# Window attention on 8 cores: one score group over both row halves, key masks on GpSimd, two banks per instruction, fp32 output product

## The diff under test

- Scores: one loop over the windows, in it both head pairs, so that neighbouring matmuls use different row halves and banks; one signal for all 16 matmuls in place of two.
- The values get the key bank in place of a score bank; the statistics columns move to the query bank.
- Keys: ScalarE copies them once (k_t), and GpSimd makes the two masked copies.
- The transposes of a strip come one step later, after the projections of a later strip; the probabilities have two buffers.
- Table, maximum, exponential, sum, reciprocal, division and the copy of the transposes handle both banks or all heads in one instruction; the subtraction stays at one per head pair.
- The output product is one plain fp32 matmul; the high and low parts of outputs and weights go.

```diff
-        v_bank, y_bank = score_banks[:, HP_ORDER[1], :], pt_banks[:, HP_ORDER[0], :]
-        stat_cols = k_bank[:, TOK:TOK + 2]
+        v_bank, y_bank = k_bank, pt_banks[:, HP_ORDER[0], :]
+        stat_cols = q_bank[:, TOK:TOK + 2]
...
-            def normalise_probs(st, k):
-
-                hp = HP_ORDER[k]
-                pool.wait_ge(sums_inverted, st.n * 2 + k + 1)
-                heads = probs[:, 2 * hp:2 * hp + 2].rearrange("p h j k -> p (h j) k")[:, :, 0:N]
-                inv = inv_sums[:, 2 * hp:2 * hp + 2, :]
-                inv = bass.AP(inv.tensor, inv.offset, [inv.ap[0], [1, 2 * PAIRS], [0, N]])
+            def mask_keys(st):
+
+                pool.wait_ge(k_copied, st.n + 1)
+                at_least(pool, scores_done, st.n)
+                for slot in range(2):
+                    nc.gpsimd.tensor_scalar(k_pair[:, :, slot, :], k_t[:, :].rearrange("p (w k) -> p w k", k=N),
+                                            one_head[:, slot:slot + 1], None, ALU.mult).then_inc(k_masked, 1)
+
+            def normalise_probs(st):
+
+                pool.wait_ge(sums_inverted, st.n + 1)
+                heads = heads_of(probs[st.n % 2])
+                inv = bass.AP(inv_sums, 0, [inv_sums[:, :, :].ap[0], [1, HEADS * PAIRS], [0, N]])
                 nc.gpsimd.tensor_tensor(heads, heads, inv, ALU.mult).then_inc(probs_done, 1)
...
-                if cur is not None:
-                    normalise_probs(cur, 0)
-                    normalise_probs(cur, 1)
+                if nxt is not None:
+                    mask_keys(nxt)
                 if after is not None:
                     low_part(after)
-                if prev is not None:
-
-                    pool.wait_ge(o_hi_done, prev.n + 1)
-                    nc.gpsimd.tensor_tensor(o_lo[:, :], o_t[:, :], o_hi[:, :].bitcast(F32), ALU.subtract)\
-                        .then_inc(o_lo_done, 1)
+                if cur is not None:
+                    normalise_probs(cur)
...
+            def exponentials(st):
+
+
+                at_least(act, shifted, st.n * 2 + 2)
+                at_least(act, pt_done, st.n - 1)
+                nc.scalar.activation(heads_of(probs[st.n % 2]), logits[:, :, :, :].rearrange("p h j k -> p (h j) k"),
+                                     ACT.Exp).then_inc(exp_done, 1)
+
+            def copy_probs(st):
+
+                at_least(act, pt_done, st.n + 1)
                 at_least(act, o_done, st.n)
+                src = pt_banks.rearrange("p h (b q) -> p (h b) q", q=WPAD)[:, :, 0:N]
+                nc.scalar.copy(probs_t[:].rearrange("p h a b w q -> p (h a b w) q"), src).then_inc(pt_copied, 1)
+
+            def copy_keys(st):
                 at_least(act, k_done, st.n + 1)
...
+                if nxt is not None:
+                    copy_keys(nxt)
+                    copy_queries(nxt)
                 if prev is not None:
+                    copy_probs(prev)
+                if after is not None:
+                    high_part(after)
+                if cur is not None:
+                    exponentials(cur)
                 if nxt is not None:
+                    copy_values(nxt)
                 if prev is not None:
+                    take_outputs(prev)
...
-            def add_table(st, k):
-
-
-                hp = HP_ORDER[k]
-                at_least(dve, scores_done, st.n * 2 + k + 1)
-                scores = score_logits(hp)
+            def add_table(st):
+
+
+                at_least(dve, scores_done, st.n + 1)
                 if st.stream == "A":
                     last = int(st.strip % STRIPS == STRIPS - 1)
                     first = 0 if last else PAIRS - 1
-                    table = mask_tab[:, (last * PAIRS + first) * N:(last + 1) * PAIRS * N]
-                    table = bass.AP(table.tensor, table.offset, [table.ap[0], [N, PAIRS - first], [0, 2], [1, N]])
-                    nc.vector.tensor_tensor(scores[:, first:], scores[:, first:], table, ALU.add).then_inc(biased, 1)
+                    table = mask_tab[:, last, first * 2 * N:]
+                    table = bass.AP(table.tensor, table.offset, [table.ap[0], [0, 2], [1, (PAIRS - first) * 2 * N]])
+                    scores = pair_scores(slice(0, 2), first)
+                    nc.vector.tensor_tensor(scores, scores, table, ALU.add).then_inc(biased, 1)
                 else:
-                    if k == 0:
-                        at_least(dve, bias_in, (N + 1) * 16)
-                    table = bias_tab[:, 2 * hp * N:(2 * hp + 2) * N]
-                    table = bass.AP(table.tensor, table.offset, [table.ap[0], [0, PAIRS], [N, 2], [1, N]])
+                    if st.strip == 0:
+                        dve.wait_ge(bias_in, (N + 1) * 16)
+                    table = bass.AP(bias_tab, 0, [bias_tab[:, :].ap[0], [2 * N, 2], [0, PAIRS], [1, 2 * N]])
+                    scores = pair_scores(slice(0, 2)).rearrange("p b (j c) -> p b j c", c=2 * N)
                     nc.vector.tensor_tensor(scores, scores, table, ALU.add).then_inc(biased, 1)
-            def row_max(st, k):
-
-                hp = HP_ORDER[k]
-                at_least(dve, biased, st.n * 2 + k + 1)
-                nc.vector.tensor_reduce(neg_max[:, hp], score_logits(hp), AX.X, ALU.max, negate=True)\
-                    .then_inc(max_done, 1)
-
-            def subtract_max(st, k):
-
-                hp = HP_ORDER[k]
-                at_least(dve, max_done, st.n * 2 + k + 1)
+            def row_max(st):
+
+                at_least(dve, biased, st.n + 1)
+                scores = pair_scores(slice(0, 2)).rearrange("p b (r k) -> p b r k", k=N)
+                nc.vector.tensor_reduce(neg_max[:, :, :, :].rearrange("p b j h -> p b (j h)"), scores,
+                                        AX.X, ALU.max, negate=True).then_inc(max_done, 1)
+
+            def subtract_max(st, hp):
+
+                if hp == 0:
+                    at_least(dve, max_done, st.n + 1)
+                    at_least(dve, exp_done, st.n)
                 top = neg_max[:, hp]
                 top = bass.AP(top.tensor, top.offset, [top.ap[0], [2, PAIRS], [1, 2], [0, N]])
-                nc.vector.tensor_tensor(logits[:, hp], score_logits(hp), top, ALU.add).then_inc(shifted, 1)
...
+            def sum_probs(st):
+
+                at_least(dve, exp_done, st.n + 1)
+                nc.vector.tensor_reduce(sums[:, :, :].rearrange("p h j -> p (h j)"), heads_of(probs[st.n % 2]),
                                         AX.X, ALU.add).then_inc(sums_done, 1)
-            def invert_sums(st, k):
-                hp = HP_ORDER[k]
-                at_least(dve, sums_done, st.n * 2 + k + 1)
-                at_least(dve, probs_done, st.n * 2 + k - 1)
-                nc.vector.reciprocal(inv_sums[:, 2 * hp:2 * hp + 2, :], sums[:, 2 * hp:2 * hp + 2, :])\
-                    .then_inc(sums_inverted, 1)
+            def invert_sums(st):
+
+                at_least(dve, sums_done, st.n + 1)
+                at_least(dve, probs_done, st.n)
+                nc.vector.reciprocal(inv_sums[:, :, :], sums[:, :, :]).then_inc(sums_inverted, 1)
...
             def step(u, before, prev, cur, nxt, after):
                 if cur is not None:
-                    sum_probs(cur, 0)
+                    add_table(cur)
+                    row_max(cur)
+                    subtract_max(cur, 0)
+                    subtract_max(cur, 1)
                 if after is not None:
                     normalise(after)
-                if cur is not None:
-                    invert_sums(cur, 0)
-                    sum_probs(cur, 1)
-                    invert_sums(cur, 1)
                 earlier = step_at(u - 3)
                 if earlier is not None and earlier.stream == "A":
                     x1_stats(earlier)
@@ -718,16 +718,12 @@
                         chunk_stats(c)
                 if cur is not None and cur.stream == "A" and cur.strip + STAT_LEAD < TOTAL:
                     chunk_stats(cur.strip + STAT_LEAD)
+                if cur is not None:
+                    sum_probs(cur)
+                    invert_sums(cur)
                 at_phase(cur, (CHAN,), lambda phase, s, image: channel_stats(s, image))
                 if before is not None:
                     add_residual(before)
-                if nxt is not None:
-                    add_table(nxt, 0)
-                    row_max(nxt, 0)
-                    add_table(nxt, 1)
-                    subtract_max(nxt, 0)
-                    row_max(nxt, 1)
-                    subtract_max(nxt, 1)
...
-            def scores(hp):
-
-                channels = slice(2 * hp * HD, (2 * hp + 2) * HD)
+            def scores():
+
                 for win in range(WINS):
                     j, half = place(win)
-                    last = nc.tensor.matmul(
-                        score_banks[half * WPAD:half * WPAD + N, hp, j * 2 * N:(j + 1) * 2 * N],
-                        q_t[channels, win * N:(win + 1) * N],
```

(151 more changed lines are left out.)

29 lines of the change are left out of this document (1 added, 28 removed).

## The program it belongs to

```python
xw  = window_partition(gn(x))             # A: rolled by (-3, -3) first
q, k, v = split_heads(xw @ qkv_w + qkv_b)
attn = softmax(einsum('wnhd,wmhd->whnm', q, k) * scale + (mask if A else rel_bias))
out  = einsum('whnm,wmhd->wnhd', attn, v).reshape(-1, N, C) @ proj_w + proj_b
x = x + window_reverse(out)               # scale: 128**-0.5 in A, 32**-0.5 in B
```

## Where the time went without the edit

| | |
|---|---|
| median of 3 runs | 808.11 us (807.46 to 808.74) |
| the profiled execution | 809.6 us, span of the slowest core 807.7 us |
| spans of the 8 cores | 803.1 to 807.7 us |
| busy share: TensorE, its weight load | 97%, 87% |
| VectorE, ScalarE, GpSimd | 89%, 89%, 61% |
| chain that ended last | TensorE 88% |
| granted TensorE clock, slowest core | 0.987 |

### One profiled run, no edit

The page is one execution under the profiler, slowest core; times in us unless marked ns, Lnnn a source line. Parts: engine busy times, 40 slices in busy tenths (PEclk is TensorE's granted clock), DMA queues, the critical chain, the costliest instruction groups (busy, mean ns, idle before and its releaser), DMA issues.

```text
span 807.7 us, 37043 instructions; the slowest of 8 cores (803.1 to 807.7 us)
## 1 busy us (share of the span) xinstructions
PE 782.4 (97%) x15568; PEld 701.7 (87%) x15568; DVE 715.8 (89%) x1738; ACT 715.2 (89%) x1570; POOL 489.2 (61%) x642
## 2 busy tenths in 40 slices
PE   4799999999999999999999999999999999999995
PEld 4699899889898998988888898988988899898884
DVE  4689999999999999999999999998988988988884
ACT  0489999999999999999999999999999999999995
POOL 1256576566665666666666666656666566566563
PEclk9699999999999999999999999999999999999998
DMA  8300120011111011111011111000000000001011
GB/s 217 92 3 4 37 60 23 25 44 44 29 44 44 23 44 38 34 44 45 25 46 44 33 35 48 24 13 23 23 13 23 23 13 23 24 29 36 34 42 42
DMA packets 22317, 30.42 MB, mean 38 GB/s; under 512 B 4823, under 2 KB 21128, under 8 KB 22152
## 3 DMA queue, kind: packets, MB, share of 16 engines
q1 hardware_dynamic: 21032, 27.65, 11.3%
q10 hardware_dynamic: 1120, 0.40, 0.2%
HBM read 15.16 MB, written 12.85 MB: 35 GB/s over the span
## 4 chain that ended last, share of the span: by engine, by line
PE 88%; DVE 4%; ACT 3%; DMA 2%; issue 2%; ACTq 0%; POOL 0%; SPq 0%; POOLq 0%; DVEq 0%
PE low_banks L768 24%; PE low_banks L792 16%; PE low_banks L781 14%; PE o_banks L807 11%; PE k_bank L758 3%; PE q_bank L758 3%; PE low_banks L820 3%; PE q_bank L761 3%; PE low_banks L821 3%; PE k_bank L761 3%; PE k_bank L759 3%; PE q_bank L759 3%; PE low_banks L822 3%; DMA ident<-in_ident 1%; ACT probs L498 1%
## 5 line engine op out<-in xcount | busy, mean ns | idle before, releaser
L454 POOL TENSOR_TENSOR probs<-probs,inv_sums 128x392 f32<-128x392 f32 x256 | 212.2, 850 | 231.8 <-DVE inv_sums L701 231.6
L768 PE MATMUL low_banks<-k_pair,q_t 64*49 64x98 f32 x4096 | 213.0, 251 | 1.4 <-ACT q_t L534 1.2
L768 PEld LDWEIGHTS low_banks<-k_pair,q_t 64*49 64x49 f32 x4096 | 182.3, 120 | 20.7 <-issue 3.7
L476 POOL TENSOR_TENSOR o_lo<-o_t,o_hi 128x392 fp32r<-128x392 f32 x128 | 131.9, 1030 | 54.5 <-ACT o_hi L556 54.5
L507 ACT COPY probs_t<-low_banks 128x392 f32<-128x392 f32 x256 | 112.3, 488 | 46.1 <-PE low_banks L781 46.1
L662 DVE TENSOR_TENSOR logits<-low_banks,neg_max 128x392 f32<-128x392 f32 x256 | 143.6, 561 | 4.4
L653 DVE TENSOR_REDUCE neg_max<-low_banks 128x8 f32<-128x392 f32 x256 | 143.6, 561 | 4.4
L498 ACT ACTIVATE probs<-logits 128x392 f32<-128x392 f32 x256 | 138.2, 540 | 5.4 <-DVE logits L662 3.9
L694 DVE TENSOR_REDUCE sums<-probs 128x8 f32<-128x392 f32 x256 | 138.9, 542 | 3.7 <-ACT probs L498 0.8
L781 PE MATMUL low_banks<-ident,probs 113*128 113x113 f32 x1024 | 128.0, 268 | 1.7 <-DVE y_t L678 1.5
L443 POOL TENSOR_TENSOR xn_lo<-xn,xn_hi 128x392 fp32r<-128x392 f32 x128 | 120.8, 943 | 11.8 <-ACT xn_hi L538 11.8
(11 more groups left out here) (108 smaller groups left out, 1304.5 us busy)
## 6 DMA issues: line engine op xcount, KB each, us to landing
out<-y_t SPq DMA_DIRECT2D x64, 196.0 KB, 1.9
xr<-in_x SPq DMA_DIRECT2D x56, 206.5 KB, 2.8
xr<-in_x SPq DMA_DIRECT2D x8, 295.0 KB, 3.1
bias_tab<-in_bias_rev SPq DMA_DIRECT2D x49, 0.8 KB
mask_tab<-in_mask SPq DMA_DIRECT2D x1, 196.0 KB, 5.7
w_qkv_B<-in_qkv_w_B SPq DMA_DIRECT2D x1, 192.0 KB, 6.8
w_qkv_A<-in_qkv_w_A ACTq DMA_DIRECT2D x1, 192.0 KB, 6.3
group_avg<-in_group ACTq DMA_DIRECT2D x1, 64.0 KB, 4.0
```

Source lines behind the costliest of these rows:

```text
L454: nc.gpsimd.tensor_tensor(heads, heads, inv, ALU.mult).then_inc(probs_done, 1)
L476: nc.gpsimd.tensor_tensor(o_lo[:, :], o_t[:, :], o_hi[:, :].bitcast(F32), ALU.subtract)\
L768: last = nc.tensor.matmul(score_banks[half * WPAD:half * WPAD + N, hp, j * 2 * N:(j + 1) * 2 * N], q_t[channels, win * N:(win + 1) * N], k ...
```

## Forecast, written ahead of the run

TensorE bounds the old kernel at 5.95 us a step; then other engines take over. VectorE's 5.5 us average and some loop waits make 5.6; 0.35 times 128 saves 45 us, giving 763 us, 8 in 10 between 738 and 796.

## Measured

The edit cost 6.8% of the run time.

| | before | after |
|---|---|---|
| median | 807.97 us (806.91 to 810.15, 10 runs) | 863.62 us (861.67 to 880.37, 10 runs) |
| ratio | | 1.0684, 95% interval 1.0671 to 1.0696 |
| busy share: TensorE, VectorE, ScalarE, GpSimd | 97, 89, 89, 61% | 87, 79, 66, 78% |
| chain that ended last | TensorE 88% | GpSimd 33%, VectorE 25%, gaps 15%, TensorE 12%, ScalarE 12% |

A forecast was written before the change was run, and what follows sets the result against it.

The forecast's parts named there:

- The step of the prediction that failed: VectorE's step: resized work plus a wait for the exponential, 5.8 us for a B step, 5.2 for an A step.
- VectorE's busy work: VectorE's operations in a step: only fixed costs saved, a doubled operation going from 0.56 to about 0.95 us.
- the one through division and transposes: Loop from scores through softmax and GpSimd's division to the transposes: 10.9 us over two steps, about as near a limit.
- the one through the masks: Loop of outputs, key copy, masks, scores and attention: about 5.4 us a step, about as near a limit.
- The scores: Score matmuls on TensorE: with all four quadrants in use, 1.60 us falls to 0.8 to 1.0, saving 0.7.
- The strongest way to slower: Row halves do not overlap, scores cost 2.0 us or more: step 6.4 or more, about 865 us; slower overall 0.13.
- the output product: TensorE's output product: three one-pass fp32r matmuls become two fp32 records, 0.54 us becomes 0.70, +0.16.
- The masks: GpSimd gains two key masks of perhaps 0.6 to 0.9 us each.
- TensorE's step: TensorE's work in one step: 5.95 us of unbroken chain before, about 5.4 us needed after the change.

## Looking back

### Why the prediction was wrong: a wait of 1.0 us a step was priced at 0.1

**The outcome.** The change made the kernel 6.8% slower, 807.97 to 863.62 us; forecast were 763 us, in a range of 738 to 796. The forecast had a step of 5.6 us; the starts of VectorE's sum in three steps of the changed kernel (432.43, 439.04, 445.13, 451.56 us in its timeline) make 6.38 us each.

**The main cause is the order of two instructions of ScalarE.** In the changed kernel ScalarE's step has the cast of the next tokens (xn_hi) ahead of the exponential. VectorE has table, maximum, subtraction, then the normalised tokens, then the sum of the exponentials. Both engines work in program order. So the exponential, whose input is ready when the subtraction ends, stands behind a cast that waits for the tokens, and VectorE waits for the exponential: 31.3 us in 31 steps. Sum, reciprocal and residual then stand ahead of the next table, and the ring is closed: 6.61 us in one step where the table covers all windows, 6.43 in another. A second ring has the same cast ahead of the same exponential: division (GpSimd), transposes, their copy, cast, exponential, sum, reciprocal, division, 6.09 us from the division at 440.38 to that at 446.47. With the two ScalarE instructions exchanged, and nothing else, the kernel took 821.7 us, 42 us less. VectorE's timeline of the changed kernel, such a step with a bias table, shows it:

```profile
434.05 0.97 DVE L648 TENSOR_TENSOR low_banks<-low_banks,bias_tab 128x784 f32<-128x784 f32 x1
435.06 0.97 DVE L654 TENSOR_REDUCE neg_max<-low_banks 128x16 f32<-128x784 f32 x1
436.07 1.04 DVE L664 TENSOR_TENSOR logits<-low_banks,neg_max 128x392 f32<-128x392 f32 x2
437.02 0.66 DVE L629 TENSOR_SCALAR xn<-x1r,cur_mean_B,cur_rstd_B 128x392 f32<-128x392 f32 x1
437.60 0.55 DVE L690 BATCH_NORM_STATS2 bn_B<-x1r 128x6 f32<-128x392 f32 x1
439.04 0.97 DVE L696 TENSOR_REDUCE sums<-probs 128x16 f32<-128x784 f32 x1 [0.89 <-ACT probs L499]
```

The subtraction ends at 437.11. ScalarE's timeline of the same step has the cast, and the exponential only behind it:

```profile
437.71 0.52 ACT L531 CAST xn_hi<-xn 128x392 fp32r<-128x392 f32 x1 [0.42 <-DVE xn L629]
438.14 0.87 ACT L499 ACTIVATE probs<-logits 128x784 f32<-128x784 f32 x1
```

**The step of the prediction that failed.** It sized VectorE's work and added a wait, in its words "it now also waits for the exponential inside its step", and gave 5.8 us to a step of layer B and 5.2 to one of A, which leaves some 0.1 us for the wait; 6.61 and 6.09 were measured in a pair of steps. VectorE's busy work was sized well: 158.48 us in 192 us, at 6.38 us a step 5.27 each. So small a wait would be right if the exponential started when the subtraction ends: its 0.87 us would then lie beside VectorE's tokens and statistics, about 1.0 us. But in ScalarE's program order the cast and the copy of the transposes are ahead of it. Of the two closed loops that the prediction added up, the one through division and transposes (10.9 us over two steps) names no cast either, and it took 6.09 us in the one step above; the one through the masks (5.4 us) took 6.01 with the exponential ahead, with masks of 1.32 us each.

**The scores.** The prediction took them from 1.60 to between 0.8 and 1.0 us by the use of all four quadrants of the array; 0.86 was measured. The size held, but the cause it named is half of it, and that the sum came out is in part luck. Writing the row halves one after the other takes 1.25 us, so alternating them is worth 0.39. The Trainium skill, TensorEngine Tiling (Array Packing), section Key Properties, says that different tiles load and multiply in parallel; the trace agrees, by these two numbers. The other 0.35 us are a wait that the prediction did not name: in the kernel before, the second row half started only when ScalarE had copied the values out of its bank (the copy ends at 402.78 us, the next score record starts at 402.84), and the change gave the values another bank. The gain could not be spent: without alternation the changed kernel is only 13.5 us slower (877.17), where 0.39 us in 128 steps would be 50.

**The strongest way to slower** named 865 us, almost the time measured, for a reason that is refuted: it had the scores at 2.0 us or more because row halves would not overlap. They do, and TensorE was idle for 11% of a middle stretch. A time that fits says nothing of its cause. Its own terms, 5.95 with 0.4 for the scores and 0.16 for the output product, add up to 6.5 us a step and 880 us besides, not 6.4 and 865.

**The masks.** GpSimd's two masked copies of the keys were put at 0.6 to 0.9 us each and took 1.32. In the changed kernel this costs little: done for one window of eight they give back 6 us. But as soon as the first loop is cut they are the next limit: then the same edit gives back 33 us (821.7 to 788.5), and the complete masks in a faster form 30 us (791.4).

**TensorE's step.** Put at 5.4 us, it is 5.69 where the chain is TensorE's alone (exponential ahead, masks for one window). The output product, one fp32 matmul, takes 0.90 us in the chain instead of 0.70; that is 0.2 of the 0.3 missing. The first pass of the key projection, now behind the attention product, takes 0.37 us instead of 0.18, but the values, which stood there before, take 0.91 instead of 1.09: about 0.2 us fall on whatever follows the attention product. The transposes (0.96 for 0.92) and a gap of 0.04 are the rest.

**Summed up.** The change does free TensorE (5.95 to 5.69 us a step) and could have been 2% faster: with the exponential ahead of the cast and the masks as two-tensor products it takes 791.4 us, ratio 0.979. It came out 56 us slower: 42 us come back with the order on ScalarE, and then 30 more, which lay hidden behind that, with the masks' form. The loop that runs through GpSimd's division and the transposes is close behind the main one: with half of the division left out the changed kernel takes 847.6 us, 16 less, of the 86 that the 0.67 us a step taken off the division would be.

### What to carry to other kernels

When a change moves work between engines that each run in program order, write down for every engine the order of one step, and add up each closed ring that goes through it, with every instruction that stands ahead of the one the next engine waits for. A merged or early instruction can only be awaited as a whole, and a wait of a nearly full engine is a part of the step like its work. Where several rings are of about one length, undo one at a time and then together: here the masks looked worth 6 us, and were worth 33 once the first ring was cut.

### What the runs showed of the hardware

- On GpSimd the product of a 128x392 fp32 tensor with a scalar for each partition took 1318 ns, the same product with the scalar as a second tensor read with stride zero 847 ns.
- Beside that faster form VectorE's normalised tokens (L629 or L630, one SBUF operand) take longer. They took 478 ns each before, 524 to 527 ns in the changed kernel, 477 and 484 with the exponential ahead and masks for one window only, and beside the two-tensor masks 947 ns for A's tokens and 672 for B's:

```profile
L630 DVE TENSOR_SCALAR xn<-xr,cur_mean_A,cur_rstd_A 128x392 f32<-128x392 f32 x17 | 16.1, 947 | 0.0
L630 DVE TENSOR_SCALAR xn<-x1r,cur_mean_B,cur_rstd_B 128x392 f32<-128x392 f32 x17 | 11.4, 672 | 0.0
```

  In one such step the timeline has them side by side, and the tokens end 0.22 us after the mask:

```profile
429.88 1.11 DVE L630 TENSOR_SCALAR xn<-xr,cur_mean_A,cur_rstd_A 128x392 f32<-128x392 f32 x1
429.93 0.84 POOL L453 TENSOR_TENSOR k_pair<-k_t,one_head 128x392 f32<-128x392 f32 x1
```

  The Trainium skill, SBUF — State Buffer, section Who interferes with whom, has VectorE and GpSimd share one pair of ports, which one of them holds for a whole instruction while the other is blocked, and counts a VectorE product with a scalar among the operations that can take it. These rows fit: in all 32 steps from 300 to 500 us in which the two overlap a mask was already running when the tokens began (here the first of the two, since 429.13 us), and in 28 of them the tokens end 0.22 to 0.23 us behind the end of a mask; without overlap they took 477 and 479 ns. Whether the ports are the cause was not tried.
- A sum over 128x784 took 970 ns, two over 128x392 took 543 each: the second half costs 0.43 us.
- The 16 score records of one row half (64 channels by 49 queries, 98 columns, fp32) start within 0.68 us in the kernel before; 32 records with the row halves alternating start within 0.69 us in the changed kernel.
